# A binary 3x3 convolution with residual: adds of four PSUM banks in one VectorE instruction, from block 40 on

## What was changed

`STEPS`, the number of blocks that one step adds, is two up to block 39 as before, then four in each of 13 steps (blocks 40 to 91), and two, one and one for the last four blocks. TensorE's increment of `convolved` comes at the end of a step, so after four blocks there, and so does its wait for free banks at a step's start. `LEADS` is still two for every step. The sizes of signs, loads and stores are the same.

```diff
 LOADS = (8,) + (16,) * 4 + (8, 4, 4, 4, 2, 1, 1)
 SIGNS = (1, 1) + (2,) * 7 + (4,) * 20
-STEPS = (1, 1) + (2,) * 46 + (1, 1)
+STEPS = (1, 1) + (2,) * 19 + (4,) * 13 + (2, 1, 1)
 STORES = (1, 1) + (2,) * 19 + (8,) * 6 + (2, 2, 2, 1, 1)
```

## The computation

```python
# x: (8, 32, 384, 384) f32, W: (32, 32, 3, 3) f32
def _gn(v, G=16, eps=1e-5):          # group norm, two channels in a group
    g = v.reshape(B_, G, C_ // G, H_, W_)
    m = jnp.mean(g, axis=(2, 3, 4), keepdims=True)
    s = jnp.var(g, axis=(2, 3, 4), keepdims=True)
    return ((g - m) / jnp.sqrt(s + eps)).reshape(v.shape)
...
out = conv3x3(sign(_gn(x)), sign(W))  # padding 1
return x + out
```

## The kernel as it stood

| | us |
|---|---|
| median of three runs | 129.31 |
| the profiled execution, its own time | 129.73 |
| its span, slowest core (the cores: 125.0 to 127.7) | 127.7 |
| DVE busy in the span | 71.8 |
| PE busy in the span | 60.1 |
| ACT busy in the span | 61.8 |

### Its profile

One profiled execution on the slowest core, in us unless ns is written; L12 is line 12 of the kernel. 1 busy time (PEld: TensorE's weight loads), 2 busy tenths in 40 slices (PEclk: granted clock), 3 DMA queues, 4 the chain that ended last, 5 costly groups with the idle time before them and its releaser, 6 DMA issues.

```text
span 127.7 us, 1624 instructions; the slowest of 8 cores (125.0 to 127.7 us)
## 1 busy us (share of the span) xinstructions
PE 60.1 (47%) x618; PEld 37.5 (29%) x618; DVE 71.8 (56%) x92; ACT 61.8 (48%) x67; POOL 21.2 (17%) x53
## 2 busy tenths in 40 slices
PE   0001000100100100168879999999999999990000
PEld 0001000100100100143437565656666666650000
DVE  0004007209109019543659999999999999992000
ACT  4004008008008017443699999999999980000000
POOL 3000000000000000000078677532133130000000
PEclk9999999999999999999999999999999999999555
DMA  3999999999999999999105999999599999999970
GB/s 88 325 293 285 316 331 354 323 331 339 331 339 346 323 327 302 360 331 293 57 3 191 356 380 344 329 348 349 206 404 367 354 331 344 358 331 359 328 241 20
DMA packets 6487, 38.11 MB, mean 298 GB/s; under 512 B 720, under 2 KB 1616, under 8 KB 4944
## 3 DMA queue, kind: packets, MB, share of 16 engines
q1 hardware_dynamic: 6480, 38.01, 87.7%
HBM read 19.14 MB, written 18.87 MB: 298 GB/s over the span
## 4 chain that ended last, share of the span: by engine, by line
DVE 36%; DMA 32%; SPq 16%; issue 3%; ACT 2%; PE 2%; DVEq 0%; POOL 0%
DMA matrix_and_image<-x_pieces 32%; DVE matrix_and_image L204 30%; SPq L156 16%; DVE win_b L194 5%; ACT win_b L230 2%; PE psum L296 1%; DVE sums L170 0%; DVEq L66 0%; PE psum L270 0%; POOL win_a L247 0%; ACT scaled_totals L220 0%; DVEq L193 0%
## 5 line engine op out<-in xcount | busy, mean ns | idle before, releaser
L296 PE MATMUL psum<-win_a,sign_weights 128*64 128x384 fp8e4 x288 | 48.8, 328 | 1.0 <-DVE win_b L194 0.8
L296 PE MATMUL psum<-win_b,sign_weights 128*64 128x384 fp8e4 x288 | 48.8, 328 | 0.0
L170 DVE TENSOR_REDUCE sums<-matrix_and_image 128x1 f32<-128x3072 f32 (+3 forms) x11 | 20.9, 1898 | 41.6 <-DMA matrix_and_image<-x_pieces 41.4
L204 DVE TENSOR_TENSOR matrix_and_image<-psum,matrix_and_image 128x768 f32<-128x768 f32 (+1 forms) x50 | 43.8, 909 | 0.2 <-PE psum L296 0.2
L230 ACT ACTIVATE win_b<-matrix_and_image,minus_mean 128x1536 fp8e4<-128x1536 f32 (+2 forms) x29 | 37.4, 1346 | 0.0
L215 ACT ACTIVATE psum<-matrix_and_image 128x3072 f32<-128x3072 f32 (+3 forms) x11 | 17.3, 1571 | 41.6 <-DMA matrix_and_image<-x_pieces 41.5
L296 PEld LDWEIGHTS psum<-win_a,sign_weights 128*64 128x64 bf16 x288 | 29.5, 109 | 19.0 <-DVE win_b L194 5.9
L266 PE MATMUL psum<-sums,matrix_and_image 128*128 128x2 f32 x18 | 4.8, 338 | 53.1 <-DVE sums L170 53.1
L296 PEld LDWEIGHTS psum<-win_b,sign_weights 128*64 128x64 bf16 x288 | 29.5, 109 | 0.0
L248 POOL COPY win_a<-win_b 32x384 int32<-32x384 int32 (+3 forms) x29 | 13.5, 464 | 79.3 <-ACT win_b L230 78.5
L266 PEld LDWEIGHTS psum<-sums,matrix_and_image 128*128 128x128 f32 x18 | 4.5, 301 | 54.4 <-DVE sums L170 43.0
(11 more groups left out here) (13 smaller groups left out, 2.6 us busy)
## 6 DMA issues: line engine op xcount, KB each, us to landing
matrix_and_image<-x_pieces SPq DMA_DIRECT2D x4, 3072.0 KB, 31.7
out_rows<-matrix_and_image SPq DMA_DIRECT2D x6, 1536.0 KB, 9.4
out_rows<-matrix_and_image SPq DMA_DIRECT2D x22, 384.0 KB, 4.2
matrix_and_image<-x_pieces SPq DMA_DIRECT2D x3, 768.0 KB, 51.9
matrix_and_image<-x_pieces SPq DMA_DIRECT2D x1, 1600.0 KB, 8.6
matrix_and_image<-x_pieces SPq DMA_DIRECT2D x1, 1536.0 KB, 48.6
out_rows<-matrix_and_image SPq DMA_DIRECT2D x4, 192.0 KB, 5.4
matrix_and_image<-x_pieces SPq DMA_DIRECT2D x1, 384.0 KB, 54.6
```

Source lines behind the costliest of these rows:

```text
L170: nc.vector.tensor_reduce(total, part, AX.X, ALU.add).then_inc(dve_summed, 1)
L204: nc.vector.tensor_tensor(in_blocks[:, first:end], psum[:, bank:bank + end - first, 0:W], in_blocks[:, first:end], ALU.add).then_inc(added, 1)
L296: done = nc.tensor.matmul(psum[tile * TILE:(tile + 1) * TILE, k % BANKS, 0:W], sign_weights[:, at:at + TILE], window[:, start:start + W], ...
```

## Measured

The edit cost 4.0% of the run time.

The changed kernel takes 134.52 us (median of six runs, 133.86 to 135.31) against 129.38 us for the kernel before in the same series: a ratio of 1.0405, 95% interval 1.0367 to 1.0443, so 5.1 us slower.

What follows compares the result with a forecast made beforehand. From block 40 it took a tight VectorE-TensorE exchange as the bound, stores close behind. Steps of 2.73 us for 2.00 add 9.5 us over thirteen; after the stores' give-back 6 us remain: 135.3 us, range 132.8 to 137.8.

Steps and rivals of the forecast that it cites:

- The saving: VectorE's adds from block 40 on: one add of 1,536 columns takes about 1.72 us against 1.81 for the pair, 0.09 us a step.
- The wait: VectorE, each four-block step: after the copy it idles while TensorE does the last block; add starts about 1.09 us after copy's start.
- A step: Four blocks from block 40 on: 2.73 us in place of 2.00; thirteen steps make 9.5 us.
- The adds: VectorE's adds at the kernel's end: the last ends near 125.1 us, where it ended at 115.6 before.
- The store queue: Stores at the end: less backlog behind the adds; data end about 130 us, before near 124, so 6 us of the 9.5.
- The 3.07 MB of that sum: Store of blocks 80 to 87, released near 120.4 us, plus the last eight blocks: 9 us at 341 GB/s.
- The total: Whole changed kernel: 135.3 us, range 132.8 to 137.8; chance of slower 0.93.
- The strongest way to the other side: Copy early enough to be hidden: adds end 1.2 us sooner, stores hold the end at 129.0 us; no separate chance given.

## Looking back

### Why the prediction was right, and where its terms were off

The main cause of the measured outcome: from block 40 on, each four-bank add covers a block that TensorE can compute only after the copy standing directly ahead of that add on VectorE. VectorE idles 0.78 us in each of 13 steps, 10.1 us in all, and the last add ends 10.4 us later. About half of that reaches the time, 134.52 us against 129.38; the backlog of stores hid the rest. With the copies moved one step earlier the same kernel took 129.09 us and its adds idled 0.9 us; with the copies moved late in the kernel before, without any four-bank add, the same 0.78 us appeared and the time was 137.16 us. The prediction had this wait, its place and its cause; what it had less well are the sizes of its terms.

- *The saving was forecast as 0.09 us a step.* Measured: one add of 1,536 columns takes 1.757 us where the pair spanned 1.81, so 0.05. The forecast took the slope between 384 and 768 columns, 1.02 ns a column (548 and 940 ns); between 768 and 1,536 it is 1.06 (817 ns over 768 columns). In the trace two adds of 0.940 us span 1.81 us and not 1.88, as the record of the second starts 0.07 us before that of the first ends; so of the 0.12 us by which two adds exceed the one, only 0.05 was there to be saved. The Trainium skill, page "VectorE: DVE Perf Modes", section "The TRN2 errata", gives (N+151)/0.96 ns for an fp32 `tensor_tensor` add of N columns. Estimated by it, 1,536 columns take 1,757 ns, which the trace meets, and the smaller two 957 and 557 ns, 2% above the 940 and 548 seen.
- *The wait was forecast as 1.09 us from the copy's start to the add's.* Measured 1.12 (87.81 to 88.93). Its parts could be read before: the copy's 0.34 us, one block on TensorE, and hand-overs of a few hundredths.
- *A step was forecast at 2.73 us in place of 2.00.* Measured 2.79, half of the miss from the add and half from the wait. Thirteen steps make 10.3 us where 9.5 was forecast.
- *The adds were to end near 125.1 us.* They ended at 125.98.
- *The store queue was to give 3.5 us of it back, with the data ending about 130 us.* This is the term that was mis-sized. The data did end a little after 130 us, but the end gave back 5.5 us: 12.1 us lay between the last add and the end before, 6.6 after. (The 3.07 MB of that sum are 16 blocks of 192 KB, which is 3.15 MB or 9.2 us at 341 GB/s; this changes little.) The forecast charged the whole shift of the data's end, 124 to 130, to the time. Before the change, though, the bulk of the data was followed by about four more microseconds of span with few bytes (47 GB/s from 124 to 126 us in a span of 127.7), and after it by about two (80 GB/s from 130 to 132 in a span of 132.6). Part of this lies in which core is the slowest: in the median of the eight cores of the same two executions the spans went from 126.2 to 132.2 us and the ends of the adds from 115.6 to 126.0, so the end came 6.0 us later, as forecast, and 4.4 us were given back. Why the last stretch is shorter was not tried.
- *The total, 135.3 us, was 0.8 us high.* On the slowest cores the adds' delay was forecast 0.9 us too small, which makes the total too low, and what the stores give back 2.0 us too small, which makes it too high; together 1.1 us too high, and the rest is rounding and the difference between executions. That the two partly cancel is luck.
- *The strongest way to the other side was a copy early enough to be hidden, with adds that end 1.2 us sooner and 129.0 us, 0.3 less than before.* The order of the code ruled that out here. With the copy moved earlier the kernel took 129.09 us, but the kernel before took 128.40 in the same series: 0.7 us more and not 0.3 less. The adds ended at 116.98 us, later than the 115.60 of before. A gain of 1.2 us was not to be had: with the copy moved earlier TensorE, working without a stop, took 1.97 us for the matmuls of four blocks, and the step of before was 2.00 us.

With half of each store from block 40 on left out, so that few bytes are still to be written when the adds end, the kernel before took 120.56 us and the changed one 131.19. They are 10.6 us apart, as far as the ends of their adds (10.7). This shows the backlog of stores to be what had hidden about half of the delay.

The idle time of VectorE repeats with the same 0.78 us in every step. The Trainium skill, page "Perfetto Trace Analysis", section "Identifying Performance Opportunities", says that such consistent bubbles can mean that there isn't enough SBUF or PSUM for the next tile. That is not the cause here: with the same eight banks and the same four-bank adds the idle time fell from 10.1 to 0.9 us in all when the copy was issued one step earlier.

### What to carry to other kernels

Before an instruction is made to cover more work, list what its last part waits for, and look whether one of those things is issued by the same engine just ahead of it. If so, the larger instruction turns a dependency that was hidden under its first half into a round trip between two engines, and the lead of the small work has to grow with the size of the large. When an engine that feeds a store queue slows down, read how far the queue lags: the lag pays for part of the delay, and only the rest is seen in the time.

### What was not expected of the hardware

In the adds, the columns from 768 to 1,536 cost 1.06 ns each and those from 384 to 768 1.02, and merging two adds of 768 columns saved only 0.05 us a pair. In the changed kernel TensorE, standing still for 0.64 us in every 2.79, kept the granted clock at 1.00 in every window read in which it had work, that is at the higher of its two levels, 2.4 GHz; a lower clock is shown only in windows after its last matmul (0.89 from 128 to 130 us, 0.50 from 130 us on).
